# Dynamic 1x1 convolution on 8 cores: the order of activation and weight splits at the border of images 0 and 1

**Profiler page.** One profiled execution on the slowest core, in us unless ns is written; L12 is line 12 of the kernel. 1 busy time (PEld: TensorE's weight loads), 2 busy tenths in 40 slices (PEclk: granted clock), 3 DMA queues, 4 the chain that ended last, 5 costly groups with the idle time before them and its releaser, 6 DMA issues.

```text
span 305.2 us, 4105 instructions; the slowest of 8 cores (303.4 to 305.2 us)
## 1 busy us (share of the span) xinstructions
PE 271.4 (89%) x1472; PEld 143.1 (47%) x1472; DVE 213.6 (70%) x341; ACT 222.7 (73%) x311; POOL 169.3 (55%) x124
## 2 busy tenths in 40 slices
PE   0005699999999979999999999999999999999996
PEld 0003455555555535555555555555555555555554
DVE  2788785899988999975999869647798332222202
ACT  1001887899689399888795999778995998777730
POOL 0200000099857858864469787656399776565440
DMA  7999999817556767766643573811312333333314
GB/s 175 310 328 312 273 312 295 286 73 262 158 152 216 232 240 241 243 242 241 208 155 120 198 247 81 318 58 66 120 37 85 120 120 122 120 121 122 121 71 172
DMA packets 33045, 56.26 MB, mean 184 GB/s; under 512 B 1280, under 2 KB 31488, under 8 KB 33024
## 3 DMA queue, kind: packets, MB, share of 16 engines
q1 hardware_dynamic: 33024, 55.99, 56.0%
HBM read 30.29 MB, written 25.69 MB: 183 GB/s over the span
## 4 chain that ended last, share of the span: by engine, by line
PE 66%; DVE 9%; ACT 9%; SPq 7%; DMA 4%; issue 4%; ACTq 0%; DVEq 0%
PE product L978 10%; PE product L983 10%; PE product L987 9%; PE product L963 9%; PE product L962 9%; PE product L964 9%; DMA weight<-wt 4%; SPq L275 3%; ACT y L330 3%; SPq L281 3%; ACT x_norm L311 3%; DVE x_lo L679 3%; DVE mixed_weight L653 2%; PE product L1007 2%; PE product L1038 1%
## 5 line engine op out<-in xcount | busy, mean ns | idle before, releaser
L902 POOL TENSOR_TENSOR x_ring<-x_ring,y 128x448 f32<-128x448 f32 x108 | 166.1, 1557 | 102.2 <-ACT y L330 101.9
L330 ACT ACTIVATE y<-product,out_bias,out_scale 128x448 f32<-128x448 f32 x108 | 77.0, 717 | 23.8 <-PE product L964 16.3
L679 DVE TENSOR_TENSOR x_lo<-x_norm,x_hi 128x1792 f16<-128x1792 f32 x27 | 60.9, 2254 | 44.3 <-ACT x_hi L321 44.3
L311 ACT ACTIVATE x_norm<-x_ring,norm_bias,norm_scale 128x448 f32<-128x448 f32 x108 | 80.6, 752 | 0.0
L963 PE MATMUL product<-x_lo,w_hi 128*128 128x448 f16 x200 | 70.5, 352 | 0.0
L964 PE MATMUL product<-x_hi,w_lo 128*128 128x448 f16 x200 | 70.5, 352 | 0.0
L962 PE MATMUL product<-x_hi,w_hi 128*128 128x448 f16 x200 | 70.5, 352 | 0.0
L479 DVE BATCH_NORM_STATS2 chunk_stats<-x_ring 128x6 f32<-128x448 f32 x84 | 45.4, 610 | 1.8 <-DMA x_ring<-x 1.7
L321 ACT ACTIVATE x_hi<-x_norm 128x1792 f16<-128x1792 f32 x26 | 44.1, 1697 | 0.8
L978 PE MATMUL product<-x_hi,w_hi 128*128 128x448 f16 x200 | 41.9, 353 | 1.8 <-ACT x_hi L321 1.8
L983 PE MATMUL product<-x_hi,w_lo 128*128 128x448 f16 x200 | 41.9, 352 | 0.0
(11 more groups left out here) (122 smaller groups left out, 206.1 us busy)
## 6 DMA issues: line engine op xcount, KB each, us to landing
out<-x_ring SPq DMA_DIRECT2D x27, 896.0 KB, 4.3
x_ring<-x SPq DMA_DIRECT2D x21, 896.0 KB, 6.1
x_ring<-x SPq DMA_DIRECT2D x11, 448.0 KB, 10.7
weight<-wt SPq DMA_DIRECT2D x8, 512.0 KB, 12.1
x_ring<-x SPq DMA_DIRECT2D x6, 224.0 KB, 12.3
out<-x_ring SPq DMA_DIRECT2D x3, 224.0 KB, 2.0
params<-par SPq DMA_DIRECT2D x1, 326.0 KB, 13.8
out<-x_ring SPq DMA_DIRECT2D x2, 112.0 KB, 1.7
```

The costliest lines, as they stand in the source:

```text
L311: ins = nc.scalar.activation(xn[:, f % 2, t], ring(f)[:, t], ACT.Identity, bias=nbias[:, b % 2, t:t + 1], scale=nscale[:, b % 2, t:t + 1])
L330: nc.scalar.activation(y[:, f % 2, t], acc[k % BANKS][:, 0:COLS], ACT.Identity, bias=obias[:, t:t + 1], scale=oscale[:, f // CHUNKS % 2, t ...
L679: nc.vector.tensor_tensor(lo_of(f), norm_of(f), hi_of(f), ALU.subtract).then_inc(lo_ready, 1)
L902: nc.gpsimd.tensor_tensor(ring(f)[:, t], ring(f)[:, t], y[:, f % 2, t], ALU.add).then_inc(add_done, 1)
```

**Old kernel.**

| what | value |
| --- | --- |
| median of 3 runs | 306.46 us |
| profiled execution, its own time | 306.97 us |
| span of its slowest core (core 2), of all cores | 305.2 us, 303.4 to 305.2 us |
| TensorE (PE) busy | 271.4 us, 89% |
| ScalarE (ACT) busy | 222.7 us, 73% |
| VectorE (DVE) busy | 213.6 us, 70% |
| GpSimd (POOL) busy | 169.3 us, 55% |
| chain that ended last, share of PE, DVE, ACT | 66%, 9%, 9% |
| x_lo (L679), mean of 27 | 2254 ns |
| x_hi (L321), mean of 26 | 1697 ns |
| one tile's statistics (L479), mean of 84 | 610 ns |
| granted TensorE clock, all cores | 0.999 to 1.0 |

**Task.**

```python
def _gn(v, G=32, eps=1e-5):                       # group norm, 16 channels in a group
    g = v.reshape(B_, G, C_ // G, H_, W_)
    m = jnp.mean(g, axis=(2, 3, 4), keepdims=True)
    s = jnp.var(g, axis=(2, 3, 4), keepdims=True)
    return ((g - m) / jnp.sqrt(s + eps)).reshape(v.shape)

def _L0_conv_ref(x, ...):                         # x: (32, 512, 56, 56) f32
    pooled = jnp.mean(x, axis=(2, 3))
    h = pooled @ fc_w.T
    h = (h - abn_m) * (abn_g / jnp.sqrt(abn_v + EPS)) + abn_b
    h = jax.nn.relu(h)
    ch_att = jax.nn.sigmoid(h @ ch_w.T + ch_b)
    fl_att = jax.nn.sigmoid(h @ fl_w.T + fl_b)
    kn_att = jax.nn.softmax(h @ kn_w.T + kn_b, axis=1)
    agg_w = jnp.einsum('bk,koc->boc', kn_att, weight)      # 4 kernels mixed for each image
    xm = x * ch_att[:, :, None, None]
    y = jnp.einsum('bchw,boc->bohw', xm, agg_w)            # 1x1 convolution, 512 to 512 channels
    y = y * fl_att[:, :, None, None]
    inv = bn_g / jnp.sqrt(bn_v + EPS)
    return (y - bn_m[None, :, None, None]) * inv[None, :, None, None] + bn_b[None, :, None, None]

x = x + _L0_conv_ref(_gn(x), ...)
```

**Patch.** Three places move, all of them at the border of images 0 and 1. ScalarE does `weight_hi(1)` at place (6, 0) of the loop and no longer at (5, 2); in between lie the eviction and norm of (5, 3), `split(7)`, which makes x_hi of chunk 7, and the eviction and norm of (6, 0). VectorE does `weight_lo(1)` at (6, 1), where `split(7)` stands ahead of it in the loop body, and no longer at (5, 3). The statistics of chunks 14, 15 and 16 (image 2) go to (6, 2), (6, 3) and the first place of image 1, and no longer to (5, 2), (6, 2) and (6, 3). Nothing is computed that was not computed before.

```diff
--- before.py
+++ after.py
@@ -437,7 +437,7 @@
             act.wait_ge(bn_ready, 1)
             for f in range(TOTAL):
                 b, n = divmod(f, CHUNKS)
-                at = ({"guess": (3, 3), "exp": (4, 2), "mix": (4, 2), "split": (5, 2)} if b == 0 else
+                at = ({"guess": (3, 3), "exp": (4, 2), "mix": (4, 2), "split": (6, 0)} if b == 0 else
                       {"guess": (3, 0), "exp": (4, 0), "mix": (4, 1), "split": (5, 2)})
                 for t in range(CT):
                     if t == 0 and f >= 2 and f + SPLIT_AHEAD < TOTAL:
@@ -802,16 +802,18 @@
                 near, far = CHUNKS * (b + 1), CHUNKS * (b + 2)
                 if b == 0:
                     when = {(0, 0): near + 1, (0, 2): near + 2, (1, 0): near + 3, (2, 2): near + 4, (2, 3): near + 5,
-                            (3, 2): near + 6, (5, 2): far, (6, 2): far + 1, (6, 3): far + 2}
+                            (3, 2): near + 6, (6, 2): far, (6, 3): far + 1}
                 else:
                     when = {(0, 2): near + 3, (0, 3): near + 4, (1, 0): near + 5, (1, 3): near + 6,
                             (2, 2): far, (4, 0): far + 1, (6, 2): far + 2}
+                    if b == 1:
+                        when[(0, 0)] = near + 2
                 return when.get((n, t), TOTAL)
 
             for f in range(TOTAL):
                 b, n = divmod(f, CHUNKS)
                 at = ({"means": (3, 3), "mean": (3, 3), "var": (3, 3), "norms": (4, 0), "logits": (4, 2),
-                       "att": (4, 3), "mix": [(4, 3), (5, 0), (5, 1)], "split": (5, 3)} if b == 0 else
+                       "att": (4, 3), "mix": [(4, 3), (5, 0), (5, 1)], "split": (6, 1)} if b == 0 else
                       {"means": (2, 1), "mean": (2, 1), "var": (3, 0), "norms": (3, 1), "logits": (3, 3),
                        "att": (4, 1), "mix": [(4, 2), (5, 0), (5, 1)], "split": (6, 0)})
                 for t in range(CT):
```

**After the run.** The edit cost 10.2% of the run time.

The changed kernel took 337.25 us in the median (336.47 to 338.08 in 6 runs), the kernel before 307.0 us beside it (306.09 to 335.16 in 6); the ratio is 1.1022, with a 95% interval of 1.0983 to 1.1062. In every execution of the changed kernel there, four to eight cores had a mean granted TensorE clock near 0.90, and the ratio sets these against executions of the kernel before with all cores near 1.00; two of the six of the kernel before took 334.14 and 335.16 us.

What follows compares the result with a forecast made beforehand. TensorE was taken to bound the kernel, with its 1.85 us wait for x_hi of chunk 7 on the path that sets the end. The sum was 306.46 - 1.85 + 0.4 = 305.0 us, range 304.3 to 306.2.

Steps and rivals of the forecast that it cites:

- The wait of 1.85 us for x_hi goes.: TensorE at the end of chunk 6: its stop from 108.66 to 110.51 us disappears, x_hi being there at about 103.
- w_hi still starts when the mixed weight is there.: ScalarE, image 1: w_hi starts near 104.9 and ends near 107.5 us, ahead of TensorE's request at 108.66.
- w_lo starts at 106.9 to 107.7.: VectorE: x_lo replaces the statistics ahead of w_lo, taking 2.25 us in the mean, 2.95 where slowest.
- Its four pieces take 3.59 us as before, so TensorE waits 0.4 us.: Chunk 7: w_lo ends at 110.5 to 111.3 us, its last piece wanted at 110.76; wait 0 to 0.5, taken as 0.4.
- the way to the other side: Chunk 7: GpSimd's adds slow x_lo and w_lo, TensorE waits 3.5 us, time 308.1 us; chance of slower 0.08.
- the 306.46 us of the sum: Whole kernel: the starting time of 306.46 us, from which the forecast took 1.85 and to which it added 0.4.
- The statistics that follow have room before chunk 8.: VectorE after w_lo: x_lo is long ready and the statistics fit before chunk 8; no time was added for them.
- Less waiting is less time, microsecond for microsecond.: Path that sets the end: the 1.85 us of waiting came off the time in full, the 0.4 us went on.

**Why the prediction was wrong.**

The forecast was 305.0 us, faster by 0.5%: TensorE's wait for x_hi would go, and a wait of 0.4 us for w_lo would come. Measured were 337.25 us beside 307.0, and in a later comparison on another chip 310.96 us, in the mean of the four executions without a long fall of the clock, beside 307.24.

**The main cause of the 337 us** is the TensorE clock. In the profiled execution six of eight cores ran at a granted 0.81 from about 122 to 283 us, where a core at 1.00 did 815 matmuls in 154 us and a core at 0.81 did 675; the one core without any fall took 304.6 us, against 303.7 before. By the mean clocks, every execution of the changed kernel in the first comparison had such cores. This isn't a fixed price of the change: the kernel before took 334.14 and 335.16 us in two of six executions of that comparison, and on two other chips the changed kernel took 310 to 312 us in seven of nine executions, while the kernel before took 334 to 335 us in all seven on one of them. Both kernels stop TensorE at the border of images 0 and 1, and both fall at times; in the two traces that have the level of 0.81 it begins 4 to 12 us behind that stop. With the stop filled with spare matmuls, or removed, none of 28 executions had a core below 0.95; with it, 24 of 54 had. The two go together, but that the stop causes the fall isn't shown: where a kernel fell in every execution, it was never run with its stop filled on the same chip. Nor is it shown that the longer stop makes the fall more likely: the chips disagree (changed 8 of 8 and before 2 of 6 at first, then 1 of 4 against 7 of 7). What sets the level off stays open.

**What the change itself costs** is 1.2% (1.0122, interval 1.0067 to 1.0177, on the chip where nearly all executions of both kernels kept off 0.81). It has two parts. TensorE waits 2.9 us for w_lo where it waited 1.85 us for x_hi, which makes 1.05 us; with the new waits filled with matmuls, w_lo just as late, the kernel took 308.14 us beside 307.24. The other 3 us or so, up to 310.96 us, go with TensorE standing still in these waits: around their end the clock falls to 0.50, the lower of the two levels (1.2 GHz), for three to seven microseconds, and the slowest core sets the time. By the mean clock that shows on 26 of 32 cores in the four executions, on 2 of 80 with the waits filled, and on 5 of 144 in the kernel before.

Step by step:

- *The wait of 1.85 us for x_hi goes.* Right. x_hi of chunk 7 was done at 102.4 us, and TensorE asked for it at 107.8.
- *w_hi still starts when the mixed weight is there.* Right: 104.19 us, and no matmul waited for it.
- *w_lo starts at 106.9 to 107.7.* Right, at 106.95, but in part by luck: x_lo ahead of it took 2.95 us, the top of the assumed range, and the mixing had ended 0.7 us earlier than in the trace before.
- *Its four pieces take 3.59 us as before, so TensorE waits 0.4 us.* This step failed. They took 6.24 us, and TensorE waited 2.9. The 3.59 us were measured where GpSimd had one add of 1.14 us to do, with gaps of 2.29 and 1.86 us around it, since it had no y to add while ScalarE made w_hi. The change moves the eviction of chunk 5, tile 3, ahead of w_hi, which keeps GpSimd adding from 96.3 to 114.2 us with no pause, right beside w_lo. With the adds held back until w_lo was done, the four pieces took 2.73 us, and TensorE had no wait there. The prediction named this as the way to the other side (1.618 us for each piece, a wait of 3.5 us, 308.1 us) and gave it too little weight, although it had itself said that the adds move earlier. That the kernel with its waits filled took 308.14 us is partly luck: the wait was 2.9 us, and the kernel before took 0.8 us more on that chip than the 306.46 us of the sum.
- *The statistics that follow have room before chunk 8.* Right: no wait of TensorE for x_lo came.
- *Less waiting is less time, microsecond for microsecond.* This failed too, as a term that was missing: the sum took 1.85 us off, put 0.4 us on and held nothing for the clock, which cost some 3 us without the level of 0.81 and some 30 us with it. Waits of 0.5, 1.2 and 1.2 us with one matmul between were enough for 0.50 on most cores. What makes it come is open: in the kernel before with two waits put in behind the one for x_hi (1.85, 0.91 and 0.91 us, ten matmuls and one between) no core of the traced execution was at 0.50 there.

On the contention the Trainium skill, "SBUF — State Buffer", section "Who interferes with whom", says that a VectorE instruction with two inputs in SBUF contends with a GpSimd instruction that reads SBUF. The trace agrees: w_lo has two such inputs, the mixed weight and w_hi, and took 1.62 us for each piece beside adds and about 0.75 without; the statistics, with one input, took 610 ns in the mean before and 607 after.

Nor did holding the adds back until w_lo was done bring the gain. That kernel still took 311.2 to 311.8 us: the stores came later, so the loads of image 2 into the same buffers came later, VectorE waited 4.5 and 3.4 us for them, and TensorE stopped 1.9 to 4.9 us for the attention of image 2.

**What to carry to other kernels.**

When work moves earlier on an engine that isn't the bottleneck, look for what it releases: here one eviction moved ahead let GpSimd fill the gaps in which w_lo had run fast. A duration from the profile holds only with the neighbours that it had there; take both ends of the spread and look at which neighbours each end had. And before a difference of many per cent is put down to a change, read the granted clock of every core, and run both kernels on more than one chip: the same two kernels, changed and before, stood here at 337 to 307 and at 310 to 335.

**What the runs showed of the hardware.**

The granted clock knew a third level beside 0.50 and 1.00: 0.81. In the profiled execution cores 2 and 3 entered it at about 124.2 us of their own spans and left it at about 283.4, cores 4 and 5 went from 121.5 to 280.4, cores 6 and 7 from 124 to 283.4, and cores 0 and 1 not at all; so it came in pairs of cores, lasted about 159 us each time, and ended with TensorE as busy as before. On the second chip, in the kernel before with two more waits put in at the border, cores 2 to 5 ran at 0.81 from about 119 to 279 us, again about 160 us. In all 22 executions with such cores whose clocks are on record by core, the cores below 0.95 were whole pairs (0 and 1, 2 and 3, 4 and 5, 6 and 7), one to four of them. In the profiled execution cores 3 and 4 went to 0.81 without a level of 0.50 ahead of it, and core 0 had the 0.50 and no 0.81, so neither level needs the other. Two executions took about 360 us (the changed kernel 361.56, the kernel before 359.33), with a mean clock of 0.83 on some cores; neither was traced.

The Trainium skill, "TensorE: Matmul & The Clock Gate", section "Seeing it yourself", tells of a peak-current limiter that takes a whole die to 13/16 of the clock (81.2%) and holds it there while the load lasts. The level agrees with the 0.81 measured here. The rest doesn't: the fall took pairs of cores and not a die, and it ended while the load went on (on core 2 at 1.00 and busy 44 of 44 us from 286 to 330 us). Nor did dense matmuls on all cores bring it by themselves: all eight were at 1.00 with TensorE busy 45 of 45 us from 60 to 105 us, ahead of the stop. Here the measurement decides.
